# A decoder block on eight cores: centred values by a product, head variances with features on the partitions, whole-tile scores, and the exponential taken out of the transposition banks

## The edit

- Value weights: they are loaded transposed, TensorE multiplies them by a 128 x 128 centring matrix (`centre`), ScalarE writes the high part and VectorE the low part from PSUM.
- Head variances: one product of 512 columns with `head_mean` for each block leaves them spread over the features; ScalarE takes Ln and Exp(-0.5 x) of them over 128 x 512. The Newton rounds, the turning and the spreading are gone.
- The context values are one f32 product in place of two.
- Scores: all four banks of a tile at once; the next tile's scores wait until both halves of the subtraction are done. The shifted scores are transposed, in four groups of one bank, two banks in turn, and ScalarE's Exp reads the bank and writes the transposed probabilities to SBUF; the separate copy is gone. One bank (`mix_bank`) holds the result of the product with the values.
- The reciprocal of the softmax sums is Ln and then Exp(-x) on ScalarE.
- The gate's multiplications by the norm's weight and bias move from ScalarE to GpSimd; the ternary weights come from a comparison on GpSimd (`at_least`) and one on VectorE, without Sign on ScalarE; the clearing of `vx_bd` and the low part of the first block's gelu move from GpSimd to VectorE; adding EPS moves from VectorE to GpSimd, and one power serves two tiles.
- ScalarE's tables are loaded at three fixed places. The gelu has four banks and four buffers for each block. The second product of the feed-forward is cut into halves, with the transposition of block 1 between the halves of block 0. The second block's values are computed before its gate, ahead of the first block's `ret_values`.

```diff
-        pv_bank = [[banks[0][0], banks[0][1]], [big[:, 0, :, :], big[:, 1, :, :]]]
...
+        turn_bank, mix_bank, row_bank = banks[0], banks[1][1], banks[1][0]
...
+            def centred_values():
+                landed(eng, "centre_in")
+                landed(eng, "v_in")
+                for kc in range(KC):
+                    for mc in range(KC):
+                        mm = eng.matmul(big[:, 2, kc, mc * P:(mc + 1) * P], v_raw[:, mc, kc * P:(kc + 1) * P],
+                                        centre[:, :], start=True, stop=True)
+                mm.then_inc(S["vc"], 1)
...
+                landed(eng, "mean_in")
                 done(eng, "sqd", n)
                 done(eng, "gp", n)
-                for t in range(TP):
-                    for c in range(KC):
-                        mm = eng.matmul(banks[n][0][:, 0, (t * KC + c) * HC:(t * KC + c + 1) * HC],
-                                        y_b[n][:, c, t * P:(t + 1) * P], small[:, XJ + 2:], start=True, stop=True)
-                mm.then_inc(S["var"], 1)
+                eng.matmul(banks[n][0].rearrange("p c n -> p (c n)"), head_mean[:, :],
+                           y_b[n][:, :, :].rearrange("p c n -> p (c n)"), start=True, stop=True).then_inc(S["var"], 1)
...
-                                           [(a[n][:, kc, toks].bitcast(F32), kv_raw[:, 1, kc, :])
-                                            for a in (cT_lo, cT_hi) for kc in range(KC)])
+                                           [(cT_in[n][:, kc, toks], kv_raw[:, 1, kc, :]) for kc in range(KC)])
...
-            def rstd_rows(n):
-                landed(eng, "ident_in")
-                done(eng, "ypow", n)
-                eng.transpose(banks[n][0][0:TP * KC * HC, 0, 0:P], y_rstd[n][:, :], ident[:, :]).then_inc(S["rt"], 1)
...
-                landed(eng, "spread_in")
-                done(eng, "rt_sb", n)
-                for t in range(TP):
-                    for c in range(KC):
-                        mm = eng.matmul(banks[n][0][:, c, t * P:(t + 1) * P], spread[:, t * KC + c, :],
-                                        y_rstdT[n][:, :], start=True, stop=True)
-                mm.then_inc(S["rx"], 1)
...
+            def cross_scores(n, t):
+                i = TP * n + t
                 done(eng, "qx", n)
                 done(eng, "kx_sb", n)
-                if t == 1:
-                    part_done(eng, "xd", n, half)
-                elif n == 1:
-                    part_done(eng, "xd", 0, 2 + half)
+                if i == 0:
...
                 else:
-                    done(eng, ("kx_sb", "vbd")[half], 1 - half)
+                    eng.wait_ge(S["xd"], 2 * i)
                 for c in range(KC):
-                    for b in range(2):
-                        for r in (2 * half, 2 * half + 1):
+                    for r in range(4):
+                        for b in range(2):
                             rows, tok = slice(32 * r, 32 * r + 32), (BS // TP * t + b) * SEQ
                             mm = eng.matmul(big[b * SEQ:(b + 1) * SEQ, r, c, :], qx[n][rows, c, tok:tok + SEQ],
                                             kx[n][rows, c, 2 * t + b, :, :].rearrange("p j s -> p (j s)"),
                                             start=True, stop=True)
                 mm.then_inc(S["xs"], 1)
...
-            def prob_transposes(n, t, half):
-                part_done(eng, "xe", n, 2 * t + half)
...
-                flat = e_sb[n].rearrange("p h s -> p (h s)")
-                for r in range(2):
-                    for q in range(4):
-                        at = (4 * (2 * half + r) + q) * P
-                        mm = eng.transpose(banks[n][r][:, q // 2, q % 2 * P:(q % 2 + 1) * P],
-                                           flat[:, at:at + P], ident[:, :])
+            def shift_transposes(n, t, r):
+                i = TP * n + t
+                landed(eng, "ident_in")
+                eng.wait_ge(S["xd"], 2 * i + r // 2 + 1)
+                if 4 * i + r >= 2:
+                    eng.wait_ge(S["xp"], 4 * i + r - 1)
+                else:
+                    done(eng, "qx", 0)
+                flat = e_sb[i % 2].rearrange("p h s -> p (h s)")
+                for q in range(4):
+                    mm = eng.transpose(turn_bank[r % 2][:, q // 2, q % 2 * P:(q % 2 + 1) * P],
+                                       flat[:, (4 * r + q) * P:(4 * r + q + 1) * P], ident[:, :])
                 mm.then_inc(S["xt"], 1)
...
-                o = pv_bank[n][t]
...
+                o, p = mix_bank, pT[i % 2]
...
-                eng.activation(o[:, :, :].rearrange("p a b -> p (a b)"), raw, ACT.Sign).then_inc(S["w_sign"], 1)
...
-            def weight_sizes(k):
-                raw = (w1_raw, w2_raw)[k]
-                eng.wait_ge(S["w_sign"], k + 1)
-                eng.activation(raw, raw, ACT.Abs, accum_out=abs_sum[:, k:k + 1]).then_inc(S["w_abs"], 1)
+                eng.activation(o[:, :, :].rearrange("p a b -> p (a b)"), raw, ACT.Abs, accum_out=abs_sum[:, k:k + 1])\
+                   .then_inc(S["w_abs"], 1)
+            def head_logs(n):
+                done(eng, "var", n)
+                eng.wait_ge(S["w_zero"], 2)
+                eng.activation(y_rstd[n][:, :, :], banks[n][0][:, :, :], ACT.Ln, bias=attn_eps[:, 0:1])\
+                   .then_inc(S["vl"], 1)
+            def head_rstd(n):
+                done(eng, "vl", n)
+                eng.activation(y_rstd[n][:, :, :], y_rstd[n][:, :, :], ACT.Exp, scale=-0.5).then_inc(S["vr"], 1)
...
-            def exponent(n, t, half):
-                part_done(eng, "xd", n, 2 * t + half)
-                rows = e_sb[n][:, half * XHEADS // 2:(half + 1) * XHEADS // 2, :]
-                eng.activation(rows, rows, ACT.Exp, scale=float(XD) ** -0.5).then_inc(S["xe"], 1)
-            def probs_out(n, t, half):
-                part_done(eng, "xt", n, 2 * t + half)
-                if t == 1:
-                    tile_done(eng, "pv", n, 0)
-                copy(pT[n][:, 2 * half:2 * half + 2, :, :, :].rearrange("p r a b c -> p (r a b c)"),
-                     pairs[n][:, :, :, :].rearrange("p r a b -> p (r a b)"))\
-                    .then_inc(S["xp"], 1)
...
+            def exponent(n, t, r):
+                i = TP * n + t
+                eng.wait_ge(S["xt"], 4 * i + r + 1)
+                if r == 0 and i >= 2:
+                    eng.wait_ge(S["pv"], i - 1)
+                eng.activation(pT[i % 2][:, r, :, :, :].rearrange("p a b c -> p (a b c)"),
+                               turn_bank[r % 2].rearrange("p a b -> p (a b)"), ACT.Exp, scale=float(XD) ** -0.5)\
+                   .then_inc(S["xp"], 1)
+            def weight_logs(n, t):
+                tile_done(eng, "pv", n, t)
+                eng.activation(oT[n][:, t, :, :], mix_bank[:, 1, :].rearrange("p (c s) -> p c s", c=KC), ACT.Ln)\
+                   .then_inc(S["ln"], 1)
+            def weight_inverses(n, t):
+                tile_done(eng, "ln", n, t)
+                eng.activation(oT[n][:, t, :, :], oT[n][:, t, :, :], ACT.Exp, scale=-1.0).then_inc(S["rd"], 1)
...
-            def value_weights():
-                v_heads = v_raw[:, :, :].rearrange("p k (h d) -> p (k h) d", d=HD)
-                landed(eng, "v_in")
-                eng.tensor_reduce(v_mean[:, :], v_heads, AX.X, ALU.add).then_inc(S["w_mean"], 1)
...
-                eng.wait_ge(S["w_mean"], 2)
-                eng.tensor_tensor(v_heads, v_heads, bcast(v_mean[:, :], 2, HD), ALU.subtract)\
-                   .then_inc(S["w_mean"], 1)
-                eng.wait_ge(S["w_mean"], 3)
-                eng.tensor_copy(w_hi[:, WV, :, :], v_raw[:, :, :]).then_inc(S["w_mean"], 1)
-                eng.wait_ge(S["w_mean"], 4)
-                eng.tensor_tensor(w_lo[:, WV, :, :], v_raw[:, :, :], w_hi[:, WV, :, :], ALU.subtract)\
-                   .then_inc(S["w_lo"], 1)
+            def value_weight_low():
+                eng.wait_ge(S["wv_hi"], 1)
+                eng.tensor_tensor(w_lo[:, WV, :, :], big[:, 2, :, :], w_hi[:, WV, :, :], ALU.subtract)\
+                   .then_inc(S["wv_lo"], 1)
...
-            def head_rstd(n):
-                x, y = y_var[n][:, :], y_rstd[n][:, :]
-                done(eng, "var", n)
...
-            def head_rstd_round(n, i):
-                y, half, tmp = y_rstd[n][:, :], y_half[n][:, :], y_step[n][:, :]
-                eng.wait_ge(S["rsqrt"], RSQRT_STEPS * n + 3 * i + 3)
-                eng.tensor_tensor(tmp, y, y, ALU.mult).then_inc(S["rsqrt"], 1)
-                eng.wait_ge(S["rsqrt"], RSQRT_STEPS * n + 3 * i + 4)
-                eng.tensor_tensor(tmp, tmp, half, ALU.mult).then_inc(S["rsqrt"], 1)
-                eng.wait_ge(S["rsqrt"], RSQRT_STEPS * n + 3 * i + 5)
-                eng.scalar_tensor_tensor(out=y, in0=tmp, scalar=1.5, in1=y, op0=ALU.add, op1=ALU.mult)\
-                   .then_inc(S["ypow" if i == RSQRT_ROUNDS - 1 else "rsqrt"], 1)
...
-                tile_done(eng, "pv", n, t)
```

(86 more changed lines are left out.)

438 lines of the change are left out of this document (210 added, 228 removed).

## The program it belongs to

```python
# retention
ret = einsum('bnsd,bntd->bnst', Q, K) * D[None]
Y = einsum('bnst,bntv->bnsv', ret, V)
Yn = (Yg - mu) / sqrt(Yg.var(-1) + EPS) * gn_weight + gn_bias      # per head of 16
gate = G * sigmoid(G)
x = layernorm(x + (gate * Yn) @ W_O)
# cross-attention, 32 heads of 8, keys and values shared by 4 heads each
score = einsum('bhqd,bhkd->bhqk', qh, kh) / sqrt(8)
out = einsum('bhqk,bhkd->bhqd', softmax(score), vh)
x = layernorm(x + out @ Wfc.T + bfc)
# feed-forward
w_q = sign(w) * (abs(w) >= 0.7 * mean(abs(w)))
x = layernorm(x + gelu(x @ w1_q.T + b1) @ w2_q.T + b2)
```

## Baseline

| | |
|---|---|
| time, median of 3 (lowest to highest) | 123.18 us (123.12 to 124.99) |
| span of the profiled execution | 120.8 us (its cores 117.7 to 120.8) |
| TensorE matmul / weight load busy | 89.8 us (74%) / 78.0 us (65%) |
| VectorE busy | 90.2 us (75%) |
| ScalarE busy | 62.7 us (52%) |
| GpSimd busy | 32.3 us (27%) |
| chain that ended last: PE / DVE / ACT / issue / DMA | 49% / 23% / 11% / 7% / 6% |
| HBM read, written | 6.86 MB, 0.52 MB |

### Its profile

The page is one execution under the profiler, slowest core; times in us unless marked ns, Lnnn a source line. Parts: engine busy times, 40 slices in busy tenths (PEclk is TensorE's granted clock), DMA queues, the critical chain, the costliest instruction groups (busy, mean ns, idle before and its releaser), DMA issues.

```text
span 120.8 us, 3182 instructions; the slowest of 8 cores (117.7 to 120.8 us)
## 1 busy us (share of the span) xinstructions
PE 89.8 (74%) x1352; PEld 78.0 (65%) x1352; DVE 90.2 (75%) x168; ACT 62.7 (52%) x96; POOL 32.3 (27%) x40
## 2 busy tenths in 40 slices
PE   0099800799866799987896977899957989959910
PEld 0099700789765699984584765676835979949910
DVE  0249999987199586673987999999964995566791
ACT  4432066676969678047406763644717895018200
POOL 8400598034030000300008400000030078940240
PEclk9999995579999999999859999999999999999995
DMA  1989999960000000000000000000000000000005
GB/s 39 246 268 292 293 310 310 308 205 5 5 3 8 5 0 0 0 5 0 0 0 0 5 0 0 5 0 0 5 0 5 0 5 0 0 0 0 8 0 174
DMA packets 7086, 7.59 MB, mean 63 GB/s; under 512 B 1664, under 2 KB 6144, under 8 KB 7072
## 3 DMA queue, kind: packets, MB, share of 16 engines
q1 hardware_dynamic: 6800, 7.13, 19.6%
q10 hardware_dynamic: 272, 0.26, 0.6%
HBM read 6.86 MB, written 0.52 MB: 61 GB/s over the span
## 4 chain that ended last, share of the span: by engine, by line
PE 49%; DVE 23%; ACT 11%; issue 7%; DMA 6%; SPq 1%; POOL 1%; POOLq 0%; DVEq 0%; ACTq 0%
PE pair L427 7%; PE pair L540 7%; PE pair L476 6%; PE big L284 6%; DMA xT_in<-in_xt 6%; DVE gate_w L989 4%; PE pair L297 4%; ACT heads_b L612 4%; PE big L458 3%; PE big L297 2%; DVE v_mean L847 2%; PE pair L284 2%; PE pair L355 2%; DVE heads_b L859 2%; DVE w2q L1006 2%
## 5 line engine op out<-in xcount | busy, mean ns | idle before, releaser
L1171 POOL TENSOR_TENSOR rstd<-rstd,minus_half 128x1 f32<-128x1 f32 x12 | 6.6, 580 | 56.9 <-DVE rstd L959 56.9
L612 ACT ACTIVATE heads_b<-pair 128x1024 f32<-128x1024 f32 x8 | 8.2, 1025 | 12.8 <-PE pair L476 12.8
L975 DVE TENSOR_REDUCE e_max<-big 128x16 f32<-128x1024 f32 x8 | 9.8, 1221 | 3.1 <-PE big L458 3.0
L476 PE MATMUL pair<-ident,heads_a 128*128 128x128 f32 x64 | 9.0, 285 | 3.4 <-DVE gate_w L994 1.2
L476 PEld LDWEIGHTS pair<-ident,heads_a 128*128 128x128 f32 x64 | 7.4, 148 | 6.0 <-issue 4.4
L728 ACT ACTIVATE heads_a<-heads_a 128x1024 f32<-128x1024 f32 x8 | 8.4, 1055 | 4.8 <-DVE heads_a L983 4.8
L983 DVE TENSOR_TENSOR heads_a<-big,e_max 128x1024 f32<-128x1024 f32 x8 | 9.8, 1223 | 0.2
L458 PE MATMUL big<-v_kx,gate 32*64 32x256 f32 x128 | 8.7, 387 | 1.3 <-ACT vx_bd L612 1.3
L540 PE MATMUL pair<-w2q,w_lo 128*128 128x256 f32 x32 | 8.1, 291 | 0.0
L540 PE MATMUL pair<-w2q,w_hi 128*128 128x256 f32 x32 | 7.8, 282 | 0.0
L284 PE MATMUL pair<-w_hi,T_lo 128*128 128x256 f32 x8 | 2.3, 378 | 7.3 <-DVE w_lo L854 7.3
(11 more groups left out here) (150 smaller groups left out, 277.3 us busy)
## 6 DMA issues: line engine op xcount, KB each, us to landing
w_raw<-in_w SPq DMA_DIRECT2D x2, 1024.0 KB, 11.6
xT_in<-in_xt SPq DMA_DIRECT2D x2, 256.0 KB, 5.4
decay<-in_c_decay SPq DMA_DIRECT2D x1, 512.0 KB, 9.1
cT_in<-in_ct SPq DMA_DIRECT2D x2, 256.0 KB, 7.4
x_in<-in_x SPq DMA_DIRECT2D x2, 256.0 KB, 7.9
out<-x_b SPq DMA_DIRECT2D x4, 128.0 KB, 1.8
heads_a<-in_wqk ACTq DMA_DIRECT2D x1, 256.0 KB, 4.7
heads_a<-in_wqk SPq DMA_DIRECT2D x1, 256.0 KB, 6.4
```

The costliest lines, as they stand in the source:

```text
L476: mm = eng.transpose(banks[n][r][:, q // 2, q % 2 * P:(q % 2 + 1) * P], flat[:, at:at + P], ident[:, :])
L612: return eng.activation(o, a, ACT.Copy)
L975: eng.tensor_reduce(e_max[n][:, heads], score_rows(half), AX.X, ALU.max).then_inc(S["xm"], 1)
L1171: eng.tensor_tensor(r, r, minus_half[:, 0:1], ALU.pow).then_inc(S[f"po{k}"], 1)
```

## Forecast, written ahead of the run

The prediction took the kernel as bound by TensorE's wait for value weights, then a chain of handovers, then VectorE; gains of 6.5 + 5 + 4 = 15.5 us from 123.2 us gave 107.7 us, range 103.5 to 113.5 us.

## Measured

Change in run time: +3.8%.

The changed kernel takes 127.79 us, the median of 4 runs (127.21 to 128.47), against 123.29 us for the kernel before (123.12 to 124.99). The ratio is 1.038, with a 95% interval of 1.033 to 1.044. The prediction was 107.7 us. Some executions of a kernel are slower by some per cent, most with a lower granted clock on one die; the medians and ranges here take in all executions, and the ratios leave those out.

The account below looks back on a forecast made before the run.

Parts of the forecast that it names:

- 6.5 us of the 7.3 us wait for the value weights are gained.: Between 15 and 22 us: TensorE computes the centred value weights' low part, leaving VectorE one subtraction; 6.5 us gained.
- The handovers from there to cross-attention get 5 us shorter.: From 21.9 to 58.0 us: fewer steps in the chain of handovers, against four added 128 x 512 activations; 5 us gained.
- no engine is full, so handovers set the time: From 21.9 to 58.0 us: of 36.1 us TensorE is busy 31.3, VectorE 25.5, ScalarE 24.9; handovers set the time.
- VectorE is the limit in cross-attention; 4 us gained.: From 58.0 to 99.6 us: VectorE, busy 37.1 of 41.6 us, loses 7.0 us of reciprocals; part returns as wait, 4 us gained.
- The tail should stay about as it is.: After 99.6 us, the kernel's end: claimed to stay about the same, with no gain in the sum.
- The strongest rival: GpSimd's new work holds up VectorE (12 us) and whole-tile scores idle TensorE (9.8 us): 129.5 us; chance of slower 0.02.

## Looking back

### Why the prediction was wrong

**The main cause of the loss** is that the work for the first ternary weight stood ahead of the first norm and the softmax in two queues: a 2048-column comparison of 7.17 us on GpSimd, ahead of the first norm's inverse root, and a step of 2.34 us on VectorE, ahead of the first softmax maximum. The root was ready to start at 45.83 us and started at 50.34 us. With the comparisons behind that root and VectorE's step later, and all the same instructions, the kernel took 121.97 us in place of 127.79 us. That is 5.8 us, more than the whole loss of 4.5 us against 123.29 us. By the two traces the comparison's share up to the first maximum is 3.6 us and that of VectorE's step 2.4 us, so neither alone is shown to be the whole loss.

That cause turned the sign, and it is not the whole miss. With it taken out the kernel is still 14.3 us above the 107.7 us that were predicted. From the first value product to the first softmax maximum the forecast was 5 us less, and the measurement 12.5 us more (34.83 to 47.30 us): 17.5 us of a miss of 20.1 us.

The Trainium skill (GPSIMD Engine Reference, section Engine selection) puts elementwise work with one input on GpSimd at roughly line rate, and with two inputs at about half of VectorE's speed. The trace doesn't agree for this operation, which has one tensor as input: it took 7.17 us, against 2.34 us for VectorE's two-input step over the same columns, three times as long. The measurement decides.

Point by point:

- *"6.5 us of the 7.3 us wait for the value weights are gained."* Right: the first value product starts at 15.00 us in place of 21.90 us, 6.9 us sooner, and the wait of 7.3 us is gone.
- *"The handovers from there to cross-attention get 5 us shorter."* This step failed, and it is the one that turned the sign. The retention stretch got 3.9 us longer and the first norm's 8.5 us. The estimate counted what left the queues and gave no duration to what entered them: the comparison of 7.17 us on GpSimd and VectorE's step of 2.34 us were left out of the sum. The comparison stood in the text only as a far rival.
- *The reading "no engine is full, so handovers set the time"* was wrong for TensorE. In the 36.1 us that the prediction looked at, TensorE was busy 31.3 us, so its idle time, all that shorter handovers can give, was 4.8 us, less than the 5 us taken. Only less work on TensorE could have given more, and there was none: up to the first softmax maximum it was busy 31.29 us before and 31.47 us after, with block 1's output product (3.3 us) moved in. The average also hid that from 45.62 to 56.73 us TensorE was busy 10.70 of 11.11 us, with next to nothing to take from its waits.
- *"VectorE is the limit in cross-attention; 4 us gained."* The direction was right, and the mechanism is not shown. The stretch from the first softmax maximum to the feed-forward of block 0 went from 36.28 to 30.07 us, 6.2 us, and VectorE's busy time in it fell by 8.2 us (31.91 to 23.71). But only 3.6 us of that are reciprocals, because the last two of the four stood behind the stretch or at its very end (92.88 and 97.26 us). The step of the first ternary weight, most of block 1's norm and block 1's output product left the stretch for the one before. With VectorE's step back in it the stretch is 31.97 us long, 4.3 us less than before. No run parts the reciprocals from the moved work.
- *"The tail should stay about as it is."* Wrong by 4.8 us, from the feed-forward of block 0 to that of block 1 (14.43 to 19.23 us). With the gelu's low part moved back to GpSimd alone the kernel took 128.28 us, no gain. From a kernel with the later comparisons and that edit (122.52 us), keeping block 0's second product in one piece ahead of block 1's transposition brought the stretch to 17.83 us and the kernel to 121.58 us. The last tile's reciprocal back on VectorE brought them to 14.72 us and 119.29 us. So 3.1 us of it are shown to be ScalarE's queue: gelu waits behind a logarithm that waits 3.92 us for TensorE's last product. A part of the loss comes by way of the clock: for the same work, 172 and 173 products, TensorE was busy 12.57 us at a granted clock of 1.00 before, 14.53 us at 0.82 after, and 12.71 us at 1.00 again in the last kernel.
- *The strongest rival, 129.5 us, from GpSimd's work and whole-tile scores.* Its time was near by luck. It had GpSimd slow VectorE's operations six times by 2 us; in the first norm's stretch this happened once, by 1.8 us (2.46 us in place of 0.69), and what cost time was GpSimd's own queue. Whole-tile scores were to cost 9.8 us; VectorE's waits for scores went from 3.0 to 5.1 us in all. A chance of 0.02 for a slower kernel was far too small for a rival with an unpriced operation in it.

What stays open is most of the 3.9 us in retention. TensorE's busy time there rose by 0.7 us and its idle time by 3.2 us (3.13 to 6.33), and its pauses with no engine named rose from 1.9 to 6.1 us in all. The longest is 3.82 us, inside a group of small products. On the profiled core two pauses of 1.11 and 0.92 us on either side have 127 products between them and the long one, each time (81 + 46, then 18 + 2 + 107). On all eight cores the long pause is behind the same product, 2.4 to 3.8 us long. With only the gelu's low part moved, work of some 70 us later, it stands at the same product and is 1.9 to 4.9 us long, so its length is not set by the program alone. In the kernel with the comparisons later, the profiled core has its long pause (3.03 us) one such place, 127 products, earlier. With 12 products moved away from ahead of it, it came 13 products later. That is how a stream of instructions would look that comes in fixed pieces and isn't there in time; it is argued from the place of the pauses, and no run took it away. The kernel before had a pause of 1.45 us of this kind. One thing more is untested: retention now starts 6.9 us sooner, while the loads still run. The DMA engines were busy 0.96 of the time in the 11.7 us before the pause, and the share over all of retention is 0.43 against 0.20 before the change.

### What to carry to other kernels

Before work goes to an engine that looks idle, give the moved operation a duration on that engine, and look at what stands behind it in that engine's queue: each engine takes its calls in their order, and 7 us of work without hurry delays 1 us of work that everything waits for. Compare what a stretch is to gain with the idle time of its busiest engine: shorter handovers can give no more than that. An engine that must switch from one phase to the next (here ScalarE, from the softmax's sums to gelu) should not end the old phase with an operation that waits for another engine. Sum the gains by stretches between fixed events, not by engines over a long stretch.

### What the runs showed of the hardware

A comparison with a subtraction over 128 x 2048 f32 takes 7.17 us on GpSimd, and the gate's multiplications of 128 x 256 take 1.16 and 0.92 us on the mean there against 0.50 us on ScalarE. While the comparison ran, one of VectorE's two-input operations of 128 x 512 in SBUF took 2.46 us in place of 0.67 us, and the next one 0.69 us, on all eight cores. Its subtractions of 128 x 1024 from PSUM took 1.21 to 1.23 us throughout, also beside the second comparison (64.03 to 71.20 us).

The Trainium skill (SBUF — State Buffer, section "SBUF: two separate sides") says that VectorE and GpSimd share a pair of ports under an exclusive lock, held for the whole instruction, and that the one that comes second is fully blocked; a VectorE operation with two SBUF inputs takes part in this where GpSimd's reads SBUF. One place agrees: GpSimd's addition of 128 x 2, begun at 57.69 us beside VectorE's step over 2048 columns, ended at 59.94 us, 0.09 us behind that step, and took 2.25 us in place of 0.24. The comparison doesn't show a full block: two such VectorE operations began and ended (45.75 to 48.21 us, and 48.24 to 48.93 us) inside it (43.08 to 50.25 us), and the second was not slowed at all. The measurement decides.

With no engine named, TensorE of the changed kernel paused three times for up to 3.82 us, with 127 products and their weight loads between one pause and the next, where hundreds of products of 64 and 128 columns follow each other. Within 26.8 to 32 us of the profiled core the DMA queues moved 254 packets of data and one of instructions:

```profile
q1 hardware_dynamic: 254, 0.17, 10.2%
q8 instruction: 1, 0.02, 1.1%
```

TensorE's granted clock fell behind the waits. In the first norm's stretch it was 1.00 before the change (2.4 GHz throughout), where TensorE's longest wait was 0.3 us. After the change it was 0.83, a mean of parts at 2.4 and at 1.2 GHz, and TensorE had waited 5.94 us. The twelve products of block 1's query, from 66.6 us on, took 2.70 us at a granted clock of 0.50 (1.2 GHz).
